# Cross-attention: all main probabilities turned through memory and VectorE, and one burst scaled by GpSimd

**Profile.** How to read it: one execution, slowest core, us unless ns; L and a number is a source line. 1 busy time by engine, 2 the same in 40 slices (tenths; PEclk the granted TensorE clock), 3 DMA queues, 4 the chain that set the end, 5 groups by cost and what they waited for, 6 DMA issues and landing times.

```text
span 1278.8 us, 31553 instructions
## 1 busy us (share of the span) xinstructions
PE 1249.4 (98%) x12132; PEld 1004.3 (79%) x12132; DVE 947.5 (74%) x2065; ACT 663.2 (52%) x1868; POOL 411.9 (32%) x477
## 2 busy tenths in 40 slices
PE   9999999999999999999999999999999999999998
PEld 8988677777777777887878877878788876788886
DVE  6649688887876777877878778787776886665563
ACT  4456333433333655656556465565655743755552
POOL 3213444444441112212131221312213232565353
PEclk9999999999999999999999999999999999999999
DMA  8542144444324222324233253341424114754620
GB/s 271 168 137 67 60 159 165 146 159 146 122 69 133 83 75 89 102 66 158 84 108 116 59 166 84 103 121 59 133 79 145 51 42 132 243 191 151 201 89 23
DMA packets 141540, 152.09 MB, mean 119 GB/s; under 512 B 69769, under 2 KB 92833, under 8 KB 141394
## 3 DMA queue, kind: packets, MB, share of 16 engines
q1 hardware_dynamic: 133074, 126.49, 31.7%
q0 software_dynamic: 8320, 23.62, 5.3%
HBM read 97.35 MB, written 56.23 MB: 120 GB/s over the span
## 4 chain that ended last, share of the span: by engine, by line
PE 81%; DVE 10%; ACT 5%; issue 2%; DMA 1%; POOL 0%; SPq 0%; DVEq 0%; POOLq 0%; ACTq 0%
PE bank L71 20%; PE bank L73 18%; PE bank L72 18%; PE bank L2429 6%; PE bank L2461 4%; PE bank L2413 3%; PE bank L2444 2%; ACT b_prob L1681 2%; PE bank L1306 2%; PE bank L1276 2%; DMA raw<-in_L_xattn_Wkv_dram 1%; PE bank L1250 1%; PE bank L2994 1%; DVE b_prob L1912 1%; PE bank L2512 1%
## 5 line engine op out<-in xcount | busy, mean ns | idle before, releaser
L1681 ACT ACTIVATE b_prob<-bank,b_neg_top 128x155 f32<-128x155 f32 x496 | 187.1, 408 | 119.6 <-DVE b_neg_top L1901 119.6
L71 PE MATMUL bank<-turned_h,big_h 128*128 128x512 f32 x320 | 131.2, 410 | 3.2 <-ACT wide L1688 2.0
L1901 DVE TENSOR_REDUCE b_neg_top<-bank 128x6 f32<-128x930 f32 (+1 forms) x93 | 92.1, 1014 | 55.0 <-PE bank L2429 55.0
L73 PE MATMUL bank<-turned_h,big_l 128*128 128x512 f32 x320 | 125.3, 392 | 0.0
L72 PE MATMUL bank<-turned_l,big_h 128*128 128x512 f32 x320 | 125.0, 391 | 0.0
L71 PE MATMUL bank<-b_wo_h,b_ot_h 128*128 128x512 f32 x256 | 112.4, 439 | 2.2 <-ACT b_ws L1718 2.0
L1681 ACT ACTIVATION_READ_ACCUMULATOR b_prob<-bank,b_neg_top 128x1 f32 x496 | 104.2, 210 | 0.0
L73 PE MATMUL bank<-b_wo_h,b_ot_l 128*128 128x512 f32 x256 | 101.6, 397 | 0.0
L72 PE MATMUL bank<-b_wo_l,b_ot_h 128*128 128x512 f32 x256 | 100.9, 394 | 0.0
L1912 DVE TENSOR_TENSOR b_prob<-b_prob,b_recip 128x930 f32<-128x930 f32 (+1 forms) x93 | 95.0, 1021 | 3.2
L1616 POOL TENSOR_TENSOR b_y_rstd<-b_var,minus_half 128x1 f32<-128x1 f32 x32 | 21.8, 682 | 206.9 <-DVE b_var L1891 206.7
(11 more groups left out here) (362 smaller groups left out, 3366.3 us busy)
## 6 DMA issues: line engine op xcount, KB each, us to landing
wide<-in_L_ffn_W_dram SPq DMA_DIRECT2D x16, 1024.0 KB, 5.4
even_probs<-b_prob SPq DMA_DIRECT2D x27, 512.0 KB, 3.3
b_pt<-even_probs SPq DMA_DIRECT2D x108, 128.0 KB, 3.3
slot_rows<-empty_row SPq DMA_DIRECT2D x8, 1032.0 KB, 5.5
a_xr<-in_x_dram SPq DMA_DIRECT2D x32, 256.0 KB, 2.9
x_scratch<-a_xr SPq DMA_DIRECT2D x32, 256.0 KB, 2.5
tiles<-x_scratch SPq DMA_DIRECT2D x32, 256.0 KB, 3.9
rows<-x_scratch SPq DMA_DIRECT2D x32, 256.0 KB, 3.8
```

The source lines that it names most:

```text
L71: pe.matmul(out, lh, rh, start=first, stop=False)
L73: return pe.matmul(out, ll, rh, start=False, stop=last)
L1681: last = act.activation(prob[:, n % 2, j, h:h + 2 * L2 - 1:2], burst_banks(n, b)[:, h, o:o + L2], ACT.Exp, bias=neg_top[:, n % 2, h, j:j + 1],
L1901: dve.tensor_reduce(neg_top[:, n % 2, :, first:end], burst_banks(n, b)[:, :, 0:(end - first) * L2].rearrange("p h (j k) -> p h j k", k=L2) ...
```

**Timings so far.**

| what | value |
| --- | --- |
| median of 3 runs | 1281.37 us (1280.07 to 1284.33) |
| profiled execution, its own time | 1280.47 us |
| its span in the trace | 1278.8 us |
| TensorE busy | 1249.4 us (98%) |
| VectorE busy | 947.5 us (74%) |
| ScalarE busy | 663.2 us (52%) |
| GpSimd busy | 411.9 us (32%) |
| TensorE transposes of probabilities (L2413) | 424, 69.4 us |
| ScalarE evictions of them (L1699) | 96, 58.2 us |
| VectorE scaling of probabilities (L1912) | 93, 95.0 us, mean 1021 ns |
| store of half the main probabilities | 27 of 512 KB, 3.3 us to landing |
| loads of them | 108 of 128 KB, 3.3 us to landing |
| TensorE on the chain that ended last | 81% of the span |

**Computes.**

```python
q = _split_heads(jnp.einsum('bnd,df->bnf', x, Wq))          # 16 heads of 64
k = jnp.concatenate((nk, k), axis=-2)                       # 155 keys
v = jnp.concatenate((nv, v), axis=-2)
sim = jnp.einsum('bhid,bhjd->bhij', q * scale, k)
attn = jax.nn.softmax(sim, axis=-1)
out = jnp.einsum('bhij,bhjd->bhid', attn, v)
out = out.transpose(0, 2, 1, 3).reshape(b, -1, INNER)
out = jnp.einsum('bnf,fd->bnd', out, Wout)
```

**Patch.** The main keys of all pairs, even and odd, now go through memory in the 27 tiles, so that one round on TensorE (the rest) and one eviction are left. The store and the loads of a tile are cut in two parts, pairs 0 to 2 and pairs 3 to 7, and VectorE turns each part by two long transposes, the first part earlier in its step. In 26 of those tiles GpSimd instead of VectorE scales the first burst. The value products read all main probabilities of these tiles at a stride of two elements.

```diff
-    probs_dram = nc.dram_tensor("even_probs", (P, 4, 2 * P), F32, kind="Internal").ap()
-    moved = pt[:, 4:4 + H2 // 2, :].rearrange("p s t -> p (s t)")
+    probs_dram = nc.dram_tensor("main_probs", (PS, P, 2 * P), F32, kind="Internal").ap()
+    moved = pt[:, 4:4 + H2, :].rearrange("p s t -> p (s t)")
+    PARTS = ((0, 3), (3, PS))
...
+    def pooled(n):
+        return 1 < n < NT - G
...
# SyncE
             if crossing(n + 1):
-                cross(n + 1)
+                if pooled(n + 1):
+                    need(sp, s["s_scaled_first"], n)
+                else:
+                    need(sp, s["s_scaled"], scaled(n) + 1)
+                store_probs(n + 1, 0)
+                need(sp, s["s_scaled"], scaled(n + 1))
+                store_probs(n + 1, 1)
+                need(sp, s["o_done"], n + 1)
+                load_blocks(n + 1, 0)
+                load_blocks(n + 1, 1)
...
+        def store_probs(n, part):
+            first, end = PARTS[part]
+            even, odd = first + first % 2, first + 1 - first % 2
+            sp.dma_start(probs_dram[even:end:2, :, :].rearrange("g p k -> p g k"), prob[:, n % 2, even:end:2, 0:2 * P]).then_inc(s[f"p_stored{part}"], 16)
+            o = 2 * (REM + 1)
+            sp.dma_start(probs_dram[odd:end:2, :, :].rearrange("g p k -> p g k"), prob[:, n % 2, odd:end:2, o:o + 2 * P]).then_inc(s[f"p_stored{part}"], 16)
+
+        def load_blocks(n, part):
+            first, end = PARTS[part]
+            need(sp, s[f"p_stored{part}"], 32 * n)
             for b in range(4):
-                sp.dma_start(moved[32 * b:32 * b + 32, :].rearrange("j (g a i) -> j g a i", g=4, a=4),
-                             probs_dram.rearrange("(a j) g (b i) -> b j g a i", a=4, b=4)[b])\
-                    .then_inc(s["p_moved"], 16)
+                sp.dma_start(moved[32 * b:32 * b + 32, 2 * P * first:2 * P * end]
+                             .rearrange("j (g i) -> j g i", i=64),
+                             probs_dram.rearrange("g (a j) (b i) -> b j (g a) i", a=4, b=4)[b, :, 4 * first:4 * end, :])\
+                    .then_inc(s[f"p_moved{part}"], 16)
...
# GpSimd, ahead of the other work of step n
+        def scale_first(n):
+            hold(pool, s["s_recip"], NS * (n - 1) + 1)
+            end = BURSTS[0][1]
+            p = prob[:, n % 2, 0:end, 0:2 * L2].rearrange("p j (k h) -> p j k h", h=2)
+            pool.tensor_tensor(p, p, recip[:, n % 2, :, 0:end].rearrange("p h (j k) -> p j k h", k=1)
+                               .to_broadcast([P, end, L2, 2]), ALU.mult).then_inc(s["s_scaled_first"], 1)
...
+            if pooled(n + 1):
+                scale_first(n + 1)
...
# VectorE
+            if pooled(n) and b == 0:
+                return
...
-        def cross(n, u):
-            if u == 1:
-                need(dve, s["p_moved"], 64 * n)
-            for g in ((0, 1) if u == 1 else (2, 3)):
-                for h in range(2):
-                    o = 2 * P * g + h
-                    block = moved[:, o:o + 2 * P - 1:2]
-                    last = dve.transpose(block, block)
+        def cross(n, part):
+            first, end = PARTS[part]
+            need(dve, s[f"p_moved{part}"], 64 * n)
+            for h in range(2):
+                block = moved[:, 2 * P * first + h:2 * P * end + h - 1:2]
+                last = dve.transpose(block, block)
             last.then_inc(s["p_blocked"], 1)
...
             if tiled(n + 1):
                 top(n + 1, 1)
+            if crossing(n):
+                cross(n, 0)
...
# TensorE
             if crossing(n):
-                if u in (1, 4):
+                if u:
                     return
...
-                        if not crossing(n):
-                            turned = pt[:, 4 + head, :]
-                        elif half:
-                            turned = pt[:, 12 + 2 * g + h, :]
-                        else:
-                            turned = moved[:, 2 * P * g + h:2 * P * (g + 1) + h - 1:2]
+                        o = 2 * P * (head // 2) + h
+                        turned = moved[:, o:o + 2 * P - 1:2] if crossing(n) else pt[:, 4 + head, :]
```

More of the change, by code:

```diff
@@ L1475, in cross_attention @@
     slot_idx = sb("b_slot_idx", [P, G], I32)
-    names = ("padded wr_summed wr_negated wr_padded parted parts_kept x_loaded0 x_loaded1 x_loaded2 x_loaded3 x_normed x_turned "
+    names = ("padded wr_summed wr_negated parted parts_kept x_loaded0 x_loaded1 x_loaded2 x_loaded3 x_normed x_turned "
              "x_high x_low q_done q_evac s_done s_max s_exp s_recip s_scaled pt_turned pt_evac pt_evac_act o_done "
@@ L1480, in cross_attention @@
              "route_step route_exp counted counts_read routed scattered expert_high expert_low first_normed "
-             "first_turned first_high first_low numbered placed mine_normed mine_high mine_low p_stored p_moved p_blocked").split()
+             "first_turned first_high first_low numbered placed mine_normed mine_high mine_low p_stored0 p_stored1 p_moved0 "
+             "p_moved1 p_blocked s_scaled_first").split()
     s = {n: sem("b_" + n) for n in names}
@@ L1500, in crossed, with turns, scaled, act_copies @@
         return min(max(n - 1, 0), NT - G - 1)
-    def rounds(n):
-        return 5 * n - 2 * crossed(n)
+    def turns(n):
+        return 5 * n - 4 * crossed(n)
+    def pooled(n):
+        return 1 < n < NT - G
+    def scaled(n):
+        return NS * n - min(max(n - 1, 0), NT - G - 2)
+    def act_copies(n):
+        return 3 * n - 2 * crossed(n)
+    def dve_copies(n):
+        return 2 * (n - crossed(n))
     HERE = {0: 0, 1: 1, 2: 4, 3: 6}
@@ L1693, in pt_copy @@
                 need(act, s["o_done"], n)
[L1694 to L1699, removed]
+            if crossing(n) and u:
+                return
+            need(act, s["pt_turned"], turns(n) + u + 1)
+            act.activation(pt[:, 4 * u:4 * u + 4, :], pt_bank.rearrange("p (c t) -> p c t", c=4), ACT.Copy)\
                 .then_inc(s["pt_evac_act"], 1)
@@ L1928, in pt_copy @@
             if crossing(n):
-                if u == 4:
-                    cross(n, 1)
-                    cross(n, 4)
+                cross(n, u // 4)
                 return
-            need(dve, s["pt_turned"], rounds(n) + u + 1)
+            need(dve, s["pt_turned"], turns(n) + u + 1)
             dve.tensor_copy(pt[:, 4 * u:4 * u + 4, :], pt_bank.rearrange("p (c t) -> p c t", c=4))\
@@ L2212, in opening @@
             pt_copy(0, 1)
-            dve.memset(wr_sb[:, :, E:Q], 0.0).then_inc(s["wr_padded"], 1)
+            dve.memset(wr_sb[:, :, E:Q], 0.0).then_inc(s["padded"], 1)
             dve.wait_ge(s["wr_summed"], 1)
@@ L2298, in step @@
                 top(n + 1, 0)
-            if tiled(n):
+            if tiled(n) and not crossing(n):
                 pt_copy(n, 1)
@@ L2389, in turn_p @@
             if u == 0:
-                need(pe, s["s_scaled"], NS * n)
-            done = 2 * (n - crossed(n))
+                need(pe, s["s_scaled"], scaled(n))
+                if pooled(n):
+                    need(pe, s["s_scaled_first"], n - 1)
+            acts, dves = act_copies(n), dve_copies(n)
             if crossing(n):
-                if u in (1, 4):
+                if u:
                     return
-                if u == 0 and not crossing(n - 1):
-                    need(pe, s["pt_evac"], done)
-                need(pe, s["pt_evac_act"], 3 * n + (0, None, 1, 2)[u])
-            else:
-                evac, value = ((s["pt_evac_act"], 3 * n) if crossing(n - 1) else (s["pt_evac"], done),
-                               (s["pt_evac_act"], 3 * n + 1), (s["pt_evac"], done + 1),
-                               (s["pt_evac_act"], 3 * n + 2), (s["pt_evac_act"], 3 * n + 3))[u]
+                if not crossing(n - 1):
+                    need(pe, s["pt_evac"], dves)
+                need(pe, s["pt_evac_act"], acts)
+            else:
+                evac, value = ((s["pt_evac_act"], acts) if crossing(n - 1) else (s["pt_evac"], dves),
+                               (s["pt_evac_act"], acts + 1), (s["pt_evac"], dves + 1),
+                               (s["pt_evac_act"], acts + 2), (s["pt_evac_act"], acts + 3))[u]
                 need(pe, evac, value)
@@ L2406, in turn_p @@
                     src = flat[:, n % 2, o:o + P]
-                elif crossing(n):
-                    o = 2 * PAIR * (2 * (u - 2) + k // 2) + PAIR + 2 * (REM + 1) + k % 2
-                    src = flat[:, n % 2, o:o + 2 * P - 1:2]
                 else:
@@ L2436, in values @@
             b = n // (G * NB)
-            need(pe, s["pt_evac_act"], 3 * n + 1)
+            need(pe, s["pt_evac_act"], act_copies(n) + 1)
             need(pe, s["ot_low"], 2 * n)
@@ L2445, in values @@
                               start=g == 0, stop=False, skip_group_check=True)
-            need(pe, s["pt_evac_act"], 3 * n + 3)
             if crossing(n):
@@ L2449, in values @@
             else:
-                need(pe, s["pt_evac"], 2 * (n - crossed(n)) + 2)
```

(6 more changed lines are left out.)

**Estimate beforehand.** The prediction took TensorE to bound the cross-attention stage; two rounds fewer, about 0.8 us per tile in 27 tiles, save 22 us, most of which should show, giving 1260 us, range 1250 to 1273.

**Outcome.** The edit cost 1.2% of the run time.

The change makes the kernel slower: 1298.76 us (median, 1296.37 to 1299.88) against 1282.85 us for the kernel before on the same chip, a ratio of 1.0122 with a 95% interval of 1.0100 to 1.0145. The forecast was 1260 us. The profiled span grew from 1278.8 to 1294.7 us.

What follows compares the result with a forecast made beforehand.

Steps and rivals of the forecast that it cites:

- Two of TensorE's rounds per tile are worth 22 us: Cross-attention stage, 27 middle tiles: removing two TensorE transpose rounds and their evictions saves 22 us, at most 29 us.
- TensorE stays the bound, so most of it shows: Cross-attention stage: TensorE remains the bound after the change, so most of the 22 us should show.
- The loads land in time, with 5.8 us in hand: Second part lands near 801 to 804 us, about when VectorE reaches its transposes, 5.8 us ahead of value products.
- GpSimd is mostly idle and takes the scaling for free: Scaling of about 1.1 us leaves VectorE for mostly idle GpSimd, which needs about 2.4 us for 930 elements.
- The strongest way to slower: loads that land later than VectorE's in-order queue reaches them, at 0.11: VectorE stalls 2 us beyond its slack in each of 27 tiles, costing 54 us, about 1313 us; chance of slower 0.11.

**Why the prediction was wrong.**

The main cause of the slowdown is two stalls of VectorE's in-order queue at the border of every group of four tiles, each enough to hold TensorE, with TensorE's clock at half behind many of them. One comes from GpSimd's scaling of the first burst, the other from the transposes of the first part being put early in VectorE's step. With both undone, all main probabilities still going by memory, the kernel took 1270.23 us; with only the early transposes kept 1291.85 us; with only GpSimd's scaling kept 1284.96 us; with both, the change as it is, 1298.76 us. The kernel before took 1281 to 1283 us beside each of these runs. So the early transposes cost 21.6 us and GpSimd's scaling 14.7 us, each by itself, and together 28.5 us, less than the sum of 36.3 us, as they delay the same place. The profile agrees in size: against the kernel before, TensorE's waits for other engines grew by 28.4 us (36.0 against 7.6, between 450 and 1010 us), and the time that its clock lacks to full by 15.3 us (17.0 against 1.7); less the 22 us of work saved, that is about 22 us, in which idle time at half clock stands twice, and the change cost 15.9.

- *Two of TensorE's rounds per tile are worth 22 us.* This held, as far as a sum can show it. With both stalls removed the profiled span was 10.7 us shorter than before, although TensorE's waits had grown by 13.1 us; 1.7 us of that came from the clock, which lacked 1.7 us before and nothing now: 10.7 + 13.1 - 1.7 gives 22.1 us. The value products' new stride of two elements cost next to nothing (65.3 us of TensorE in all against 64.3).
- *TensorE stays the bound, so most of it shows.* In the change as it is this failed: nothing showed. Without the two stalls it held in part: 12.4 of the 22 us were seen, and TensorE had 13.1 us of new waits, nearly all for VectorE, which was 77% busy.
- *The loads land in time, with 5.8 us in hand.* This is the first step that failed. The time to move 1 MB, put at 7 to 10 us, was about right: 8.9 us from the first load's issue to the second part's landing in a step in the middle of a group. But the slack was read from where the kernel before had its transposes, in one such step. The change has the first part's transposes behind the second maximum, in that step 3.9 us ahead of the second part's. In the last step of a group SyncE issues 1 MB of other rows, which wait for GpSimd's scatter, ahead of the stores; the early store then gains next to nothing. With VectorE scaling and the early place VectorE stood up to 3.92 us and 32.5 us in all for the loads; with the late place 0.7 us in all. The amount of data alone was not the cause: it was the same in both.
- *GpSimd is mostly idle and takes the scaling for free.* This failed. The scaling's length was right (2.42 us against 2.4). But in the last step of a group it stands in GpSimd's order behind four scatters and ahead of the inverse root that VectorE waits for (4.88 us), and it holds up VectorE instructions beside it: the residual add in the first step of a group (2.20 us for 0.74). With GpSimd's scaling put alone into the kernel before, that kernel took 1301.36 us against 1281.21; there VectorE did not wait for the inverse root, but its own scaling of the second burst took 5.7 us instead of 1.13 in the last step of five groups. How the 14.7 us that GpSimd's scaling costs with the late transposes divide between the order and the stretched instructions was not separated: with the early transposes kept and VectorE scaling only in the last step of a group the time stayed at 1298.86 us, as the wait at the early transposes took over.
- *The strongest way to slower: loads that land later than VectorE's in-order queue reaches them, at 0.11.* Its mechanism was half of what happened; its size, a stall of 2 us beyond the slack in all 27 tiles and 1313 us, was not. VectorE's stalls were up to 3.9 us for the loads and 4.9 us for the inverse root, at one border in four tiles, and GpSimd's half was not in it.
- *The clock* had no place in the sum. With eight of thirteen idle stretches of TensorE of 1.8 to 3.8 us it fell to half for several us, a shortfall of 17.0 us in the kernel after against 1.7 before; as part of it falls in idle time, this is an upper bound on its price. What decides which stretch brings the fall was not separated.

**What to carry to other kernels.**

Before work is moved to an idle engine, read its place in that engine's order in every kind of step, above all those with rare extra work, and what the instructions behind it release; a busy share of 32% says nothing of that. An instruction that waits for a transfer belongs as late in an in-order queue as its user allows. If undoing one suspect changes little, undo the others with it before it is cleared: two stalls at one place hide each other.

**What was not expected of the hardware.**

VectorE's residual add and norm of x lasted until 0.3 to 0.6 us behind the end of GpSimd's scaling (2.20 and 1.93 us for 0.74 and 0.55), while its 32x32 transposes and statistics beside it kept their length. VectorE's scaling of 930 elements, 1.13 us by itself, was held longer still: 5.72 us with GpSimd's scaling, an inverse root and an add of 512 elements running one behind the other beside it, and 2.88 us with the inverse root and the add alone. And TensorE, after 60 us without a pause of over 1.2 us, ran at half clock after one idle stretch of 3.4 us, from about 591 to 597 us, as matmuls every 0.43 us instead of 0.23 show.
